# Normalised tiles stored and turned as two f16 parts, and a reordered front, in a gated cross-attention layer with a routed feed-forward

## The chip, the cores and the metric

The kernel runs on one core of one Trainium2 chip. The metric is the device time of one execution in microseconds; the kernel before takes 1980.82 us (median of three runs, 1977.69 to 1983.84).

## The reference, cut to what matters

The input x is 2 batches of 2048 rows of 512. Layer 1 is a cross-attention block without a softmax: because the attention weights are plain products of normalised queries and keys, keys and values can be contracted first, and the kernel does so (mT, and with the output weights Wp, 8 tiles of 128 rows per batch). Layer 2 is a router with 8 experts, each of which takes its 256 best rows of a batch.

```
xa  = x + tanh(g0) * block(layernorm(x), ctx)
      block: Q = LN(x);  q = l2norm(LN1(Q) @ wq);  k, v from LN1(ctx)
             x1 = Q + (q k^T) v @ wo + bo
             x1 + gelu(LN2(x1) @ w1 + b1) @ w2 + b2
z   = layernorm(xa)
s   = softmax(z @ Wg^T)                 # 8 experts
for each expert e, batch b: I = top 256 rows by s[:, e]
      new[I] += s[I, e] * (gelu(z[I] @ W1[e] + b1[e]) @ W2[e] + b2[e])
out = xa + tanh(g1) * new
```

All large products are done in float16 with each operand split into a high and a low part, in three passes (high-high, high-low, low-high), so one f32 product is three f16 products.

## The kernel before, in words

The rows are worked in 32 tiles of 128 rows, four to a chunk, eight chunks. After a prologue come 19 phases: eight dense phases g = 0 to 7, in which the feed-forward of chunk g (hidden, down) runs, and eleven routed phases (items), each with one expert; the first six items take 256 rows, the last five 512. A phase has 32 slots. On TensorE an even slot issues one group of `hidden` (12 products of 512 columns, 256 in the short items), an odd one a group of `down`. Into the slots a list written by hand, `phase_events`, puts the events of other chunks, and each engine walks the same list in its own order, so an event's place is its place in five in-order queues.

The events of a tile j in phase g for the next chunk g+1 are: r, u (statistics on DVE), N and Q (normalise), a (split the normalised tile into two f16 parts: ScalarE the high, DVE the low; SP turns both with a transposing DMA), B and C (the two halves of the query product, 12 matmuls each; ScalarE squares, DVE sums and normalises the heads), d (split and turn the queries), F (24 matmuls with Wp; DVE adds the residual and normalises, POOL applies gain and bias), g (split and turn the result). `START` gives the slot where a tile's events begin. For the previous chunk g-1 they are: Y, y (statistics of the finished rows), Z (make z on DVE, SP stores it to z_scratch in HBM), H (four f32 transposes of z on TensorE, DVE copies the result out of PSUM) and L (four f32 products with the 8 router columns; DVE copies the logits). H and L stand at `ROUTE` and two or three slots behind it. Events that write PSUM outside the main product take the two banks of `pa` in turn.

In the last chunk H and L of its four tiles stand in item 0 (slots 8 to 12). From the logits the top-k search of a batch follows (s1, ex, s2, px, pt, then eight steps kc, k, then th, tt, cp, and lists O, M per expert). POOL gathers an item's rows of z from z_scratch by an indirect DMA; event T then splits a gathered tile (ScalarE high, DVE low) into one shared buffer, t_parts, from which SP turns it.

The prologue prepares keys, values, mT and Wp (events P, t, c, K, V, m, W) and then the four tiles of chunk 0, the front; there the turning is done by TensorE (A, D/E and G, f32 transposes), and DVE adds the low parts. `first_front` gives the order of the front and `prologue_schedule` mixes in W (one f32 product each, split on ScalarE and DVE) and w (the first dense weights, loaded through three staging tiles). X computes the joint statistics of four tiles. A to E share the two banks of `pa`; K, V, m and W rotate through four banks of `py`. F does everything from adding the residual to normalising.

The waits that matter in the steps: `free_bank` (an event waits until the event two before it in the list has left its bank), in `event` of TensorE for L (on H's copy), in `turn_tokens` (on the split) and in `make_z` (on the stores).

Of the kernel before, what the change touches and what calls it, by code (L numbers as in the profile page):

```python
# [82 lines left out]
def first_front():
    order = ("A0 N1 Q1 B0 C0 D0 E0 A1 N2 B1 C1 F0 Q2 D1 E1 A2 N3 B2 C2 G0 F1 Q3 D2 E2 A3 "
             "B3 C3 G1 F2 D3 E3 G2 F3 G3")
    return [(e[0], 0, int(e[1])) for e in order.split()]


def prologue_schedule():
    front = first_front()  # L90

    def upto(name, j):
        n = front.index((name, 0, j)) + 1
        out = front[:n]
        del front[:n]
        return out
# [3 lines left out]
    out += [("K", 1), ("V", 0), ("X", 0), ("V", 1), ("K", 2), ("V", 2)] + upto("C", 0)  # L100
    out += [("m", 0), ("m", 1), ("m", 2), ("m", 3)] + upto("A", 1)
    out += [("W", n) for n in range(4)] + upto("C", 1) + [("W", n) for n in range(4, 8)] + upto("A", 2)
    out += [("W", 8), ("W", 9)] + upto("C", 2) + [("W", 10)] + upto("A", 3) + [("W", 11), ("W", 12)]
    out += upto("C", 3) + [("W", 13)] + upto("G", 1) + [("W", 14), ("W", 15)]
    out += upto("E", 3) + [("X", 1)] + upto("G", 2) + [("w", i) for i in range(3)] + upto("F", 3)
    out += [("w", 3)] + front + [("w", 4), ("w", 5)]
    return out
# [46 lines left out]
def phase_events(g):  # L154
# [82 lines left out]
    if i == 2:  # L237
        put(6, ("th", 1))
        put(7, ("tt", 1))
        put(9, ("cp", 1))  # L240
        lists(2, 1, 11)
        put(17, ("gather", 3))
        lists(0, 1, 18)
# [1644 lines left out]
```

## Time and profile before

| | |
|---|---|
| median of three runs | 1980.82 us (1977.69 to 1983.84) |
| the profiled execution's own time | 1981.99 us |
| its span, first to last instruction | 1980.3 us |
| mean granted clock of TensorE | 0.977 |
| TensorE matmul busy | 1827.4 us, 92% |
| DVE busy | 1274.1 us, 64% |
| ScalarE busy | 679.3 us, 34% |
| POOL busy | 425.2 us, 21% |

The profile is of one execution. Its busy times are sums over stages with different limits, so a step is priced in the stage where it stands. A matmul row of a timeline merges instructions that follow each other; its length includes the last one's way through the array, so what a group costs the engine is the distance to the start of the next row. The granted clock is a share of full speed.

### The profile page before, as it was taken

The page shows a single profiled execution, that of the slowest core. Times are in us where ns is not written, and L with a number is a line of the kernel's source. Part 1 is how long each engine was busy: PE and PEld are TensorE (multiplying, and loading weights), DVE is VectorE, ACT ScalarE, POOL GpSimd, SP SyncE. Part 2 cuts the span into 40 slices and gives each one's busy share as a digit, 9 for nine tenths or more (in the row PEclk, how much of TensorE's full clock was granted, in tenths as well). Part 3 has the DMA queues.
Part 4 walks back from the last instruction along what each step waited for, and adds up shares of the span by engine and source line. Part 5 has one row for each costly group of instructions (what it writes and reads, how often), then busy time and mean ns, then how long its engine had stood idle before and what let it go on. Part 6 is the DMA issues. An engine that isn't in the chain of part 4 may idle for free.

```text
span 1980.3 us, 25749 instructions
## 1 busy us (share of the span) xinstructions
PE 1827.4 (92%) x9588; PEld 911.9 (46%) x9588; DVE 1274.1 (64%) x2951; ACT 679.3 (34%) x1035; POOL 425.2 (21%) x319
## 2 busy tenths in 40 slices
PE   4866899999999999998998999999999999999995
PEld 2432344444444444443443445666666444444442
DVE  7766677776676767767677767678556464554441
ACT  3122333222222222232222234445545444454441
POOL 3222231222322322313212200011221211303012
PEclk9887999999999999999999999999999999999998
DMA  5201343221223221321222245436645545535431
GB/s 197 78 11 70 86 106 80 54 48 49 59 59 96 53 51 52 64 59 38 54 59 48 48 139 170 134 99 192 168 136 129 162 119 152 160 110 151 134 106 22
DMA packets 250716, 188.28 MB, mean 95 GB/s; under 512 B 157587, under 2 KB 204835, under 8 KB 250335
## 3 DMA queue, kind: packets, MB, share of 16 engines
q1 hardware_dynamic: 243422, 169.84, 30.8%
q0 software_dynamic: 7168, 16.78, 4.6%
q8 instruction: 77, 1.26, 0.3%
q14 instruction: 49, 0.39, 0.1%
HBM read 121.57 MB, written 27.26 MB: 75 GB/s over the span
## 4 chain that ended last, share of the span: by engine, by line
PE 67%; DVE 22%; DMA 4%; ACT 3%; issue 2%; POOL 1%; SPq 0%; POOLq 0%; ACTq 0%; DVEq 0%
PE ph L1662 26%; PE py L1697 24%; PE pa L1662 12%; DVE sb_hreg L1480 2%; DMA sb_qreg<-sb_wp 2%; DVE sb_wp L1248 1%; DVE sb_nwt L1112 1%; DVE sb_nwt L1110 1%; PE pa L1742 1%; DVE sb_nwt L1141 1%; DVE sb_qreg L1150 1%; DVE sb_nwt L1114 1%; PE py L1662 1%; DVE sb_qb_xh L1201 1%; ACT sb_hreg L1053 1%
## 5 line engine op out<-in xcount | busy, mean ns | idle before, releaser
L1480 DVE SCALAR_TENSOR_TENSOR sb_hreg<-sb_hreg 128x512 f16<-128x512 f32 (+1 forms) x304 | 213.8, 704 | 358.5 <-ACT sb_hreg L1053 357.5
L1662 PE MATMUL ph<-sb_arena,sb_w 128*128 128x512 f16 (+1 forms) x1920 | 401.2, 360 | 8.7 <-DVE sb_w L1125 7.2
L1697 PE MATMUL py<-sb_w,sb_hreg 128*128 128x512 f16 x1728 | 399.2, 379 | 5.7 <-DVE sb_hreg L1480 5.6
L1697 PE MATMUL py<-sb_wq_wp,sb_hreg 128*128 128x512 f16 x1344 | 313.5, 379 | 13.0 <-DVE sb_hreg L1480 12.9
L1662 PE MATMUL ph<-sb_arena,sb_wq_wp 128*128 128x512 f16 (+1 forms) x1728 | 313.1, 332 | 0.0
L1662 PEld LDWEIGHTS ph<-sb_arena,sb_w 128*128 128x128 f16 x1920 | 187.6, 99 | 198.5 <-issue 16.0
L1697 PEld LDWEIGHTS py<-sb_w,sb_hreg 128*128 128x128 f16 x1728 | 167.5, 99 | 197.4 <-DVE sb_hreg L1480 10.7
L1662 PEld LDWEIGHTS ph<-sb_arena,sb_wq_wp 128*128 128x128 f16 x1728 | 168.5, 98 | 133.2
L1048 ACT ACTIVATE sb_hreg<-ph,sb_b1m 128x256 f32<-128x256 f32 (+1 forms) x176 | 100.1, 569 | 355.1 <-PE ph L1662 355.0
L1044 ACT ACTIVATE sb_hreg<-ph,sb_b1d 128x512 f32<-128x512 f32 x128 | 87.7, 685 | 339.1 <-PE ph L1662 339.0
L1697 PEld LDWEIGHTS py<-sb_wq_wp,sb_hreg 128*128 128x128 f16 x1344 | 129.0, 98 | 162.9 <-DVE sb_hreg L1480 20.1
L1662 PE MATMUL pa<-sb_wq_wp,sb_qreg 128*128 128x512 f16 x672 | 159.7, 397 | 27.9 <-DMA sb_qreg<-sb_wp 24.0
L1662 PE MATMUL pa<-sb_wq_wp,sb_xT 128*128 128x512 f16 x768 | 172.9, 382 | 4.2 <-DVE sb_xT L1135 2.9
L1053 ACT ACTIVATE sb_hreg<-sb_hreg 128x512 f16<-128x512 f32 (+1 forms) x304 | 170.9, 562 | 9.7
L915 POOL TENSOR_TENSOR sb_arena<-sb_arena,sb_gs 128x512 f32<-128x512 f32 x32 | 44.8, 1399 | 485.4 <-DVE sb_arena L1510 485.4
L993 ACT ACTIVATE sb_sq<-pa 128x512 f32<-128x512 f32 x64 | 38.2, 597 | 314.9 <-PE pa L1662 231.5
L866 POOL TENSOR_TENSOR sb_arena<-sb_arena,sb_rows 128x512 f32<-128x512 f32 x32 | 40.5, 1266 | 450.0 <-DVE sb_arena L1219 450.0
L1662 PEld LDWEIGHTS pa<-sb_wq_wp,sb_xT 128*128 128x128 f16 x768 | 75.6, 99 | 98.5 <-issue 9.6
L1662 PEld LDWEIGHTS pa<-sb_wq_wp,sb_qreg 128*128 128x128 f16 x672 | 67.4, 101 | 115.3 <-issue 40.9
L854 POOL TENSOR_TENSOR sb_qb_xh<-sb_qb_xh,sb_rows 128x512 f32<-128x512 f32 x32 | 52.7, 1646 | 226.2 <-DVE sb_qb_xh L1206 226.2
L1485 DVE SCALAR_TENSOR_TENSOR sb_wq_wp<-sb_wp,sb_wq_wp 128x1024 f16<-128x1024 f32 x68 | 88.8, 1306 | 14.6 <-ACT sb_wq_wp L1064 14.4
L1215 DVE SCALAR_TENSOR_TENSOR sb_qb_xh<-pa,sb_qb_xh 128x512 f32<-128x512 f32 x28 | 19.4, 691 | 121.1 <-PE pa L1662 121.1
(233 smaller groups left out, 1932.9 us busy)
## 6 DMA issues: line engine op xcount, KB each, us to landing
sb_wp<-in_L_ffn_W_dram SPq DMA_DIRECT2D x152, 512.0 KB, 4.4
sb_xin<-in_x_dram SPq DMA_DIRECT2D x32, 256.0 KB, 2.6
out_dram<-sb_arena SPq DMA_DIRECT2D x32, 256.0 KB, 2.4
z_scratch<-sb_z SPq DMA_DIRECT2D x30, 256.0 KB, 2.3
sb_z<-in_L_xattn_w_dram SPq DMA_DIRECT2D x22, 256.0 KB, 3.1
sb_rows<-in_L_ffn_b_dram SPq DMA_DIRECT2D x11, 256.0 KB, 5.0
sb_zT<-in_L_xattn_w_dram SPq DMA_DIRECT2D x10, 256.0 KB, 3.3
sb_arena<-in_L_xattn_wk_dram SPq DMA_DIRECT2D x4, 512.0 KB, 8.8
```

Source lines behind the costliest of these rows:

```text
L854: ch(pool.tensor_tensor(xh, xh, g1r, ALU.mult))
L866: pool.tensor_tensor(a, a, tb2r, ALU.add).then_inc(acc_ready, 1)
L915: ch(pool.tensor_tensor(y, y, gs[:, e, at:at + 1].broadcast_to([P, D]), ALU.mult))
L993: act.activation(sq[:, :], bank_for(e), ACT.Square).then_inc(act_aux, 1)
L1044: act.activation(gf[:, s % 2, :], ph[:, s % 2, :], ACT.Gelu, bias=b1d[:, s:s + 1], scale=QK_BACK).then_inc(gelu_done, 1)
L1048: act.activation(gf[:, s % 2, 0:N], ph[:, s % 2, 0:N], ACT.Gelu_apprx_tanh, bias=bias, scale=QK_BACK).then_inc(gelu_done, 1)
L1053: act.activation(hT[:, s % 2, 0, 0:N], gf[:, s % 2, 0:N], ACT.Copy, scale=HS).then_inc(h_high, 1)
L1110: ch(TT(w, y, y, ALU.mult))
L1480: STT(hT[:, i, 1, 0:N], gf[:, i, 0:N], HS, hT[:, i, 0, 0:N], ALU.mult, ALU.subtract).then_inc(h_split, 1)
L1485: STT(lo, raw_up(n), WS, hi, ALU.mult, ALU.subtract).then_inc(mw_lo, 1)
L1662: x = mm(out, lhs(a, k), rhs(b, k), start=(k == 0 and i == 0), stop=(k == n - 1 and i == 2))
L1697: x = mm(py[:, q, :], hT[:, s % 2, a, j * P:(j + 1) * P], w_of(b), start=(s == 0 and i == 0), stop=(s == FT - 1 and i == 2))
```

## The change

Four things change together.

1. *Normalised tiles as two parts.* z is scaled by 64 and split into a high and a low f16 part when it is made (Z: ScalarE copies the high part; new event e: DVE subtracts the low). SP stores the parts (the same 256 KB a tile) and turns them with a transposing DMA into zT. H is gone. L is four times two f16 products on the turned parts, with a router matrix that is also split (wgT with 16 columns); DVE adds the two halves with a small reduction. Gathered tiles are parts already: T on ScalarE and DVE is gone, SP turns the gathered tile itself, and POOL's next gather into that tile waits for the turn.
2. *Other slots.* START, F, g, kc, k, pt and the router events move by a slot or two, both in the dense phases and in items 0 and 2.
3. *The prologue's front* has an order of its own, written out. The second half of m and W8 to W15 come later, X(1) is replaced by r and u, and F is divided into F (add the residual) and f (normalise).
4. *A PSUM bank for each kind of event in the prologue.* A wait is for the bank's last user by name.

```
-START = (0, 5, 11, 16)
-ROUTE = (10, 16, 21, 26)
+START = (0, 6, 11, 16)
+ROUTE = (11, 17, 22, 28)
+FRONT = ("m0 m1 D0 E0 A1 N2 W0 W1 W2 W3 B1 W4 W5 W6 W7 C1 r0 r1 F0 D1 E1 A2 N3 u0 f0 Q2 B2 C2 F1 G0 D2 E2 A3 m2 f1 Q3 B3 C3 F2 G1 "
+         "D3 E3 m3 f2 w0 W8 W9 F3 G2 w1 f3 W10 W11 W12 W13 W14 W15 G3 w2 w3 w4 w5 r2 r3")
...
             put((6, 12, 17, 23)[j], ("Z", g - 1, j))
-            put(ROUTE[j], ("H", g - 1, j))
-            put(ROUTE[j] + 2 + j // 3, ("L", g - 1, j))
+            put((7, 13, 18, 24)[j], ("e", g - 1, j))
+            put(ROUTE[j], ("L", g - 1, j))
...
-            for off, name in ((0, "a"), (2, "B"), (2, "C"), (4, "d"), (7 + j % 2, "F"), (11, "g")):
+            for off, name in ((0, "a"), (2, "B"), (2, "C"), (4, "d"), ((8, 7, 7, 8)[j], "F"), ((11, 10, 10, 11)[j], "g")):
...
-    if 1 <= g < DENSE - 1:
+    if g < DENSE - 1:
         put(1, ("u", g + 1, 1))
...
-            put(5 + j // 2, ("Z", 7, j))
-        put(8, ("H", 7, 0))
-        put(9, ("H", 7, 1), ("L", 7, 0))
...
+            put((5, 6, 10, 11)[j], ("Z", 7, j))
+            put((7, 8, 11, 12)[j], ("e", 7, j))
+            put((11, 12, 14, 15)[j], ("L", 7, j))
+        put(16, ("s1", 1), ("ex", 1), ("s2", 1), ("px", 1))
...
+    PRO_BANK = {"A": ("ph", 0), "G": ("ph", 0), "F": ("ph", 1), "B": ("pa", 0), "C": ("pa", 1), "D": ("py", 2), "E": ("py", 3)}
+        def kv_at(e):
+            return KV[e] % 4 if e[0] not in ("m", "W") else KV[e] % (4 if e[0] == "W" and e[1] >= 10 else 2)
...
             def store_z(c, j):
-                sp.wait_ge(z_ready, 4 * c + j + 1)
+                sp.wait_ge(z_lo, 4 * c + j + 1)
...
+            def turn_z(c, j):
+                if c == CHUNKS - 1 and j == 1:
+                    sp.wait_ge(pe_aux, U["C", c, 3] + 1)
+                elif c == CHUNKS - 1 and j > 1:
+                    sp.wait_ge(pe_aux, U["L", c, j - 2] + 1)
+                elif c or j:
+                    n = 4 * c + j - 1
+                    sp.wait_ge(pe_aux, U["L", n // 4, n % 4] + 1)
+                sp.dma_start_transpose(out=zT_slot(c, j).rearrange("p h k n -> p (h k) n"),
+                                       in_=z_parts(c, j)).then_inc(s_zT[j % 2], 16)
...
-                sp.wait_ge(t_lo, TURN[i, q] + 1)
+                sp.wait_ge(s_g[q], GATHERED[i, q])
...
-                        pool.wait_ge(t_lo, TURN[before, q] + 1)
+                        pool.wait_ge(s_tT[q], GATHERED[before, q])
...
+                elif name == "Z":
+                    c, j = i
+                    act.wait_ge(z_ready, 4 * c + j + 1)
...
+                        act.wait_ge(s_zst[n % 2], z_turn(n // 4, n % 4))
+                        act.wait_ge(s_zT[n % 2], z_turn(n // 4, n % 4))
+                    act.activation(z_parts(c, j)[:, 0:D], z_slot(c, j), ACT.Copy).then_inc(z_hi, 1)
...
+            def z_part(c, j):
+                v.wait_ge(z_hi, 4 * c + j + 1)
+                TT(z_parts(c, j)[:, D:2 * D], z_slot(c, j), z_parts(c, j)[:, 0:D], ALU.subtract).then_inc(z_lo, 1)
...
-                    pe.wait_ge(aux_done, U["H", *i] + 1)
-                    src = zT_slot(*i)
+                    pe.wait_ge(s_zT[j % 2], z_turn(c, j))
+                    src = zT_slot(c, j)
                     for k in range(K):
-                        x = mm(out[:, 0:E], src[:, k, :], wgT[:, k, :], start=(k == 0), stop=(k == K - 1))
+                        mm(out[:, 0:2 * E], src[:, 0, k, :], wgT[:, k, :], start=(k == 0), stop=False, skip_group_check=True)
+                        x = mm(out[:, 0:E], src[:, 1, k, :], wgT[:, k, 0:E], start=False, stop=(k == K - 1), skip_group_check=True)
```

## Rows read from the trace of the kernel before

**Rows 1.** The page's slices: the granted clock in tenths, 40 equal slices.

```profile
PEclk9887999999999999999999999999999999999998
```

**Rows 2.** Windows: stretch, length, busy us (instructions) per engine, granted clock, DMA share, GB/s.

```profile
70.90:191.20 120.30, 83.32 (x354) 42.76 (x353) 77.57 (x205) 26.59 (x46) 28.96 (x22) 0.83 0.13 42
630.00:767.00 137.00, 132.06 (x628) 62.42 (x627) 94.90 (x248) 34.52 (x52) 35.80 (x25) 0.99 0.23 54
637.90:641.30 3.40, 3.39 (x10) 1.25 (x11) 0.57 (x2) 0.00 (x0) 0.00 (x0) 0.58 0.61 154
```

**Rows 3.** TensorE's waits from 330 to 1180: total us, times, longest us.

```profile
PE pa L1662 <- DMA sb_qreg<-sb_wp: 21.2, 9, 3.8
PE pa L1742 <- DVE sb_zT L1442: 4.6, 5, 1.1
PE pa L1662 <- issue: 3.9, 2, 3.0
```

**Rows 4.** Timeline of TensorE, dense phase: start, length, operation, count [idle before].

```profile
616.58 5.34 PE L1662 MATMUL pa<-sb_wq_wp,sb_xT 128*128 128x512 f16 x24
...
637.91 7.03 PE L1662 MATMUL pa<-sb_wq_wp,sb_qreg 128*128 128x512 f16 x24 [3.04 <-issue]
...
657.72 0.60 PE L1655 MATMUL pa<-sb_ident,sb_z 128*128 128x128 f32 x4
658.16 2.75 PE L1697 MATMUL py<-sb_w,sb_hreg 128*128 128x512 f16 x12
...
663.34 0.95 PE L1742 MATMUL pa<-sb_wgT,sb_zT 128*128 128x8 f32 x8
664.15 2.75 PE L1697 MATMUL py<-sb_w,sb_hreg 128*128 128x512 f16 x12
...
692.29 5.34 PE L1662 MATMUL pa<-sb_wq_wp,sb_qreg 128*128 128x512 f16 x24 [0.86 <-issue]
...
774.42 7.03 PE L1662 MATMUL pa<-sb_wq_wp,sb_qreg 128*128 128x512 f16 x24 [3.08 <-DMA sb_qreg<-sb_wp]
```

**Rows 5.** Timeline of TensorE, phase 7: a list's products and the group behind.

```profile
1207.15 0.95 PE L1782 MATMUL pa<-sb_wg_vals,sb_qreg 128*128 128x3 f16 x32
1207.95 2.75 PE L1662 MATMUL ph<-sb_arena,sb_w 128*128 128x512 f16 x12
```

**Rows 6.** SP's issue of a query turn; DMA issues with KB and median us to landing.

```profile
687.96 1.78 SPq L761 DMA_TRANSPOSE sb_qreg<-sb_wp  x1
...
z_scratch<-sb_z SPq DMA_DIRECT2D x30, 256.0 KB, 2.3
...
sb_xT<-sb_wp SPq DMA_TRANSPOSE x28, 3.1
sb_qreg<-sb_wp SPq DMA_TRANSPOSE x28, 4.2
```

**Rows 7.** Timeline of TensorE, prologue: F of tile 0, and hidden(0,0) with hidden(0,1).

```profile
107.38 8.01 PE L1662 MATMUL ph<-sb_wq_wp,sb_qreg 128*128 128x512 f16 x24 [4.00 <-DVE sb_wq_wp L1598]
...
191.18 7.06 PE L1662 MATMUL ph<-sb_arena,sb_w 128*128 128x512 f16 x24 [1.46 <-issue]
```

**Rows 8.** Timeline of DVE, prologue: C of tile 1, F of tile 0.

```profile
100.61 0.69 DVE L1141 TENSOR_REDUCE sb_nwt<-sb_sq 128x8 f32<-128x512 f32 x1 [1.90 <-ACT sb_sq L993]
...
104.84 2.48 DVE L1598 SCALAR_TENSOR_TENSOR sb_wq_wp<-py,sb_wq_wp 128x512 f16<-128x512 f32 x4
115.42 0.69 DVE L1215 SCALAR_TENSOR_TENSOR sb_qb_xh<-ph,sb_qb_xh 128x512 f32<-128x512 f32 x1 [8.10 <-PE ph L1662]
...
116.81 0.69 DVE L1220 BATCH_NORM_STATS2 sb_st<-sb_qb_xh 128x6 f32<-128x512 f32 x1
...
120.45 1.59 DVE L1201 TENSOR_SCALAR sb_qb_xh<-sb_xin,sb_mv,sb_stat 128x512 f32<-128x512 f32 x1
```

**Rows 9.** TensorE's waits from 191.2 to 330, phase 0.

```profile
PE ph L1662 <- DVE sb_w L1125: 7.2, 5, 2.5
```

**Rows 10.** TensorE's waits from 1252 to 1980, the routed phases.

```profile
PE py L1697 <- DVE sb_hreg L1480: 17.1, 26, 1.6
```

More of the change, by code:

```diff
@@ L76 @@
 STEPS = 8
-AUX = {"A", "B", "C", "D", "E", "F", "G", "H", "L", "pt", "k", "tt", "cp", "M"}
+AUX = {"A", "B", "C", "D", "E", "F", "G", "L", "pt", "k", "tt", "cp", "M"}
 AUX_ACT = {"A", "B", "C", "D", "E", "G"}
-START = (0, 5, 11, 16)
-ROUTE = (10, 16, 21, 26)
[L83 to L86, printed above, removed]
-def prologue_schedule():
[L90 to L96, printed above, removed]
+START = (0, 6, 11, 16)
+ROUTE = (11, 17, 22, 28)
+FRONT = ("m0 m1 D0 E0 A1 N2 W0 W1 W2 W3 B1 W4 W5 W6 W7 C1 r0 r1 F0 D1 E1 A2 N3 u0 f0 Q2 B2 C2 F1 G0 D2 E2 A3 m2 f1 Q3 B3 C3 F2 G1 "
+         "D3 E3 m3 f2 w0 W8 W9 F3 G2 w1 f3 W10 W11 W12 W13 W14 W15 G3 w2 w3 w4 w5 r2 r3")
+def prologue_schedule():
     out = [("P", i) for i in range(4)] + [("t", i) for i in range(3)] + [("P", i) for i in range(4, 8)]
     out += [("c", 0), ("K", 0)] + [("P", i) for i in range(8, 12)]
[L100 to L106, printed above, removed]
+    out += [("K", 1), ("V", 0), ("X", 0), ("V", 1), ("K", 2), ("V", 2)]
+    out += [("A", 0, 0), ("N", 0, 1), ("Q", 0, 1), ("B", 0, 0), ("C", 0, 0)]
+    for e in FRONT.split():
+        if e[0] in "mWw":
+            out.append((e[0], int(e[1:])))
+        elif e[0] in "ru":
+            out.append((e[0], 1, int(e[1:])))
+        else:
+            out.append((e[0], 0, int(e[1:])))
     return out
@@ L237, in phase_events @@
     if i == 2:
[L238 to L243, printed above, removed]
+        put(7, ("th", 1))
+        put(8, ("tt", 1))
+        put(10, ("cp", 1))
+        lists(2, 1, 12)
+        put(18, ("gather", 3))
+        lists(0, 1, 19)
         put(25, ("T", 3, 2))
-        put(27, ("T", 3, 3))
+        put(26, ("T", 3, 3))
         lists(1, 1, 25)
@@ L298, in build @@
     out_rows = t["out"].rearrange("b s d -> (b s) d")
-    z_rows = [nc.dram_tensor(f"z_scratch{b}", (S, D), F32, kind="Internal").ap() for b in range(B)]
+    z_rows = [nc.dram_tensor(f"z_scratch{b}", (S, 2 * D), F16, kind="Internal").ap() for b in range(B)]
     wp_rows = nc.dram_tensor("wp_scratch", (P, 8192), F16, kind="Internal").ap()
@@ L548, in build @@
         n_hi, n_lo, s_nT = sem("xn_high"), sem("xn_split"), sem("xn_turned")
-        t_hi, t_lo, s_tT = sem("token_high"), sem("token_split"), sem("token_turned")
+        z_hi, z_lo = sem("z_high"), sem("z_split")
+        s_zT = [sem(f"z_turned{j}") for j in range(2)]
+        s_tT = [sem(f"token_turned{q}") for q in range(4)]
         s_wst = sem("wp1_stored")
@@ L642, in build @@
         KV = {e: n for n, e in enumerate(kv_list())}
+        def kv_at(e):
+            return KV[e] % 4 if e[0] not in ("m", "W") else KV[e] % (4 if e[0] == "W" and e[1] >= 10 else 2)
+        BEFORE, user = {}, {}
+        for name, *i in PRO:
+            es = {"c": [("c", n) for n in range(3)], "K": [("K", i[0], h) for h in range(2)],
+                  "V": [("V", i[0], h) for h in range(2)]}.get(name, [(name, *i)])
+            for e in es:
+                if e in KV or e in U:
+                    at = ("py", kv_at(e)) if e in KV else PRO_BANK[name]
+                    BEFORE[e] = user.get(at)
+                    user[at] = e
         KV_ACT = {e: n for n, e in enumerate(e for e in kv_list() if e[0] in ("t", "K", "W"))}
@@ L938, in _ @@
             pool.memset(mT[:, :, :, :].rearrange("p b c n -> p (b c n)"), 0.0).then_inc(s_mz, 1)
-            for e in first_front():
-                event(*e)
+            for e in PRO:
+                if e[0] in ("N", "Q", "f") and e not in (("N", 0, 0), ("Q", 0, 0)):
+                    event(*e)
             norm_affine(1, 0)
@@ L1705, in event @@
                 out = bank_for(e)
[L1706 removed]
+                if e in PRO:
+                    after_user(BEFORE[e])
+                else:
                     free_bank(e)
[L1708 to L1709 removed]
                 if name == "A":
@@ L1858, in _ @@
                     i = g + 1 - DENSE
-                    pe.wait_ge(s_tT, 16 * TURN[i, turn_tiles(i)[-1]] + 16)
+                    for q in turn_tiles(i):
+                        pe.wait_ge(s_tT[q], GATHERED[i, q])
                 if g + 1 < PHASES:
```

125 lines of the change are left out of this document (59 added, 66 removed).

## The prediction

> **What bounds the kernel now.** I read the slices, then the windows, then TensorE's waits, then one dense phase instruction by instruction, then the prologue. The granted clock is lowest in the second to fourth of 40 slices and all but full from there on [rows 1], and the windows say why: from 70.9 to 191.2 us, in the front of chunk 0, TensorE is busy 83.3 of 120.3 us at a mean clock of 0.83, while a dense phase (630 to 767) has it busy 132.1 of 137.0 at 0.99 [rows 2]. So there are two regimes: a prologue held by a chain over four engines, and a body held by TensorE itself, where each matmul taken away comes off the end. What is left idle in the body from 330 to 1180 us is mostly waiting for the turned queries, 21.2 + 3.9 us, and 4.6 us for the copy of the turned z [rows 3].
>
> **The dense phases.** One period is 136.5 us (the F of tile 0 starts at 637.91 and at 774.42 [rows 4]). Working upward: 32 hidden and down groups of 2.59, four B and C pairs and four F of 5.18, four H, four L, and waits.
>
> *Router on TensorE.* An H runs 0.60 but holds TensorE 0.44 (657.72 to 658.16); an L holds it 0.81 (663.34 to 664.15) [rows 4]. The new L is eight f16 products with 16 and 8 columns; the nearest row, a list of 32 f16 products with 3 columns, holds it 0.80, so 0.025 each [rows 5] and 0.20 for an L. Per tile 0.44 + 0.81 - 0.20 = 1.05, per phase 4.2 us. Bounds: 0.6 per L if f16 gained little (2.6 a phase), nothing for L (5.0).
>
> *Waits in front of F.* Tile 0: B and C start at 616.58 and end near 621.8, the queries' turn lands 4.2 us after issue [rows 6], and F starts at 637.91 after 3.04 idle [rows 4]. The chain C to F is so 16.1 us, and the five groups between give 12.95. F moves from slot 7 to slot 8, one group later: 15.54, which leaves 0.5. With the wait its tail goes: that F took 7.03 instead of 5.34, and the window behind it (637.9 to 641.3) had a granted clock of 0.58, mostly the lower level [rows 2]; 1.7 us. The F of tile 2 waited 0.86 [rows 4]: its turn was issued at 687.96 [rows 6], landed 4.2 later, and nothing of that chain moves; H and most of L, which had filled the gap (0.44 + 0.61), are gone, so it waits about 1.9, 1.0 more. Tile 1 comes a slot closer to its C and just fits (0 to 1.5); the F of tile 3 keeps six slots. The x turn of tile 1 moves from slot 5 to 6, behind the ScalarE copy of z: I charge 0.5 before its B. The L of tile 3 no longer waits for a DVE copy (4.6 us in five waits, 0.9 each [rows 3]): it sits four slots behind its own turn.
>
> Sum per phase: 4.2 + 2.5 + 1.7 + 0.9 - 1.0 - 0.5 - 0.3 (tile 1) = 7.5, call it 8 with the search phases, whose first wait is 3.8 [rows 3]. Six phases (1 to 6): 48 us. Bounds 5 and 9.5 a phase: 30 to 57. Phase 7 has neither B, C nor F and gains only the router's 4 us.
>
> *What is added and hidden there.* Per tile one ScalarE copy, one DVE subtraction (in the place of the DVE copy of H, of the same size) and on SP one more turn of 256 KB behind the store. Both are done four slots, over 10 us, before L asks. ScalarE now stands at Z until DVE has made z; behind it wait a gelu and, at slot 6, the x copy charged above; the gelu is needed three slots later. On SP the new pair stands before the next load of x and before the query turn two slots on, with 10.4 us of F, B and C between them. The small reduction in place of the logit copy costs DVE a tenth or two.
>
> A row and a rule differ here: a 256 KB turn lands in 3.1 us, the plain store of 256 KB in 2.3 [rows 6]. The Trainium skill, Advanced Engine Details and Errata, section X-Bar Transpose (TRN2), says that "TRN2 transpose DMAs are as fast as regular DMAs"; by that the two waits of item 0 below would be 0.8 shorter each and the whole sum about 1.6 us lower.
>
> **The prologue.** Up to the C of tile 0 nothing moves. Then m0, m1 (two of four), D, E, A, eight W through two banks, and B and C of tile 1 among them: walking PE, ScalarE and DVE with the same durations I get the normalisation of tile 1 done at about 108, against 104.84 now [rows 8]. But its F now follows C without waiting for the four last W (107.38 after 4.00 idle before, 8.01 long at the lower clock [rows 7]), D/E and A have banks of their own, and DVE becomes the one engine that is never free. Its steps have prices: C's sum and normalisation 100.61 to 104.84, 4.2; F 1.4 (115.42 to 116.81); f 3.6 (116.81 to 120.45) [rows 8]; each split of a product 0.6 to 0.7; u0 24 small instructions of 0.2, 4.9. In the new order behind 108:
> r0 r1 1.7, F0 1.4, D1 E1 1.3, A2 N3 1.1, u0 4.9, f0 3.6, Q2 B2 1.2, wait for the second square 0.9, C2 4.2: 20.3.
> F1 1.4, G0 0.6, D2 E2 1.3, A3 0.6, m2 0.9, f1 3.6, Q3 B3 1.2, wait 0.9, C3 4.2: 14.7.
> F2 1.4, G1 0.6, D3 E3 1.3, m3 0.9, f2 3.6, w0 0.6, W8 W9 1.3, F3 1.4, G2 0.6, w1 0.6, f3 3.6, W10 to W15 3.7, the hops to G3 1.8: 21.4.
> That is 164.4. DVE instructions that fall beside POOL's run longer (the one at 120.45 took 1.59 [rows 8], about 1.0 more than its like); three such, and hidden(0,0) starts at 167.5 instead of 191.18 [rows 7]: 23.7 us earlier. The joint statistics X1 are gone from this stretch (they are r and u now), and u1 moves on into slot 1 of phase 0.
> Given back: behind G3 stand w2 to w5, r2 and r3 on DVE before chunk 1's first N, and the 2 MB store of WP1 lands only then; ScalarE holds its x copy for both. I charge 3.5. Net 20. Bounds: 27 if nothing is given back, 8 if the chain stays bound by ScalarE hops.
>
> **Phase 0** waits 7.2 us for dense weights [rows 9]; its first F saves a wait, which those loads take up: 0, between 5 gained and 4 lost.
>
> **Item 0** (the first routed phase) routes the last four tiles in half-length slots. It saves 4.2 on TensorE. But store and turn of a tile, 2.3 and 3.1 [rows 6], must land before tiles 2 and 3 may reuse the two slots, and the third turn is held for the first L: I charge two waits of about 3, net 2 lost (4 gained to 6 lost). The top-k of batch 1 starts two slots later and its lists one; the gather that follows has seven slots.
>
> **Routed phases.** 32 ScalarE copies and 32 DVE splits of gathered tiles go, turns read the gathered tile. TensorE waits 17.1 us there for the split of h [rows 10], but the waits that I followed stand behind weight conversions and a split slowed beside POOL, not behind those copies: 2 gained, 0 to 10.
>
> **Sum.** 48 + 4 + 20 + 0 - 2 + 2 = 72. The profiled execution took 1981.99 (span 1980.3), so 1910; it stands 1.2 us over the median of the three runs, 1980.82, so 1909.
>
> **Rivals.**
> - *The front hands it back* (chance 0.17). Phase 0 is held by its weight loads, through three staging tiles, and by the late WP1 store; u1 lies in its first slots. Then most of the 20 returns as waits and the body alone counts: about 1926. For it: the 7.2 us of [rows 9]. Against: the loads are issued earlier too.
> - *The routed phases were held by the removed copies* (0.08): the 17.1 us mostly go, 1895. Against: the longest of the waits I followed had a conversion in front.
> - *The new turns delay the old ones* (0.05), the other side. If a z turn is issued less than 3 us ahead of a query turn, it starts 3.1 later: tiles 0, 1 and 2 wait 3.1 more each, tile 3 0.9, and the first three then exceed the 3.0 after which the clock had fallen, 1.7 each: 15.3 a phase, 92 in six, 2001. It decides from 12 us a phase on, two tiles and their clock. For it: SP issues in order, and DVE reaches a split many microseconds late (the turn at 687.96 came 11 us behind its C). Against: at least two slots and an F, B, C between the two turns.
> The Trainium skill, DMA: Bandwidth & Descriptors, section Two DMAs through the same engine are not ordered, says that in one queue descriptors start in order but are pipelined; by it such a delay would be a part of 3.1, and the rival less than its 92.
> - *L waits for its turn after all* (0.05): the change does not take the router off TensorE's path. Each of 28 L waits 1 to 2 us: 42 back, 1951.
>
> **Chances.** The forecast, 0.65, with 1892 to 1928 as its own range. Two runs of this kernel within about 0.3% are no difference. Faster 0.94 (all but the third rival, with something for a mishap I did not see), same 0.02, slower 0.04. All gaining bounds at once would be 57 + 4 + 27 + 5 + 4 + 10 = 107, which is 1874, and all losing ones 30 + 4 + 8 - 4 - 6 = 32, which is 1949; they are not likely together, and the rivals lie beyond the losing side more than beyond the other, so the range is 1882 to 1950.
>
> **What would show it.** hidden(0,0) near 168; no idle above 1 us and no 7 us F at tile 0 of phases 1 to 6; idle near 2 us at tile 2; a phase period of 128 to 129; L in 0.2; no L waiting in phases 1 to 7 and two waits in item 0. Wrong would be idle in front of many L, query turns landing later than 4.2 after issue, or a phase 0 that lasts over ten microseconds longer.

## The result, and the profile after

The changed kernel takes 1935.72 us (median of four runs, 1932.0 to 1936.15) against 1981.59 before: a ratio of 0.9766, 95% interval 0.9746 to 0.9786. That is 46 us less, not the 72 forecast: inside the range of 1882 to 1950, but outside 1892 to 1928, the forecast's own. The profiled execution has a span of 1934.4, against 1980.3; with 1936.15 it is the longest of its four.

The starts of hidden(g,0) in TensorE's timelines cut both traces into the same stretches:

| stretch | before | after | difference | forecast |
|---|---|---|---|---|
| prologue, to hidden(0,0) | 191.2 | 171.7 | -19.5 | -23.7 |
| phase 0 | 141.9 | 152.8 | +10.9 | +3.5 (given back) |
| phase 1 | 136.6 | 131.4 | -5.2 | -8 |
| phases 2, 3, 4 | 136.6, 136.5, 136.6 | 129.7, 129.6, 129.7 | -6.9 each | -8 each |
| phases 5, 6 (with the search) | 141.0, 140.1 | 137.0, 137.0 | -4.0, -3.1 | -8 each |
| phase 7 | 91.8 | 88.0 | -3.8 | -4 |
| items 0 and 1 | 97.5 | 97.7 | +0.2 | +2 |
| items 2 to the end | 630.6 | 629.9 | -0.8 | -2 |

The page's slices of the granted clock after, against [rows 1]: the fourth is at 9 instead of 7, the second and third stay at 8.

```profile
PEclk9889999999999999999999999999999999999998
```

Windows after: the front, phase 0, a dense phase (against [rows 2]) and phase 5. Columns: stretch, its length, busy us (instructions) of PE, PEld, DVE, ACT, POOL, granted clock, DMA share, GB/s.

```profile
69.00:171.70 102.70, 79.87 (x356) 41.90 (x355) 78.73 (x199) 25.08 (x44) 28.96 (x22) 0.92 0.08 24
171.70:324.50 152.80, 134.56 (x576) 57.16 (x577) 107.22 (x246) 51.22 (x83) 38.72 (x26) 0.94 0.37 98
585.60:715.20 129.60, 125.58 (x609) 56.86 (x608) 94.93 (x245) 36.57 (x56) 35.63 (x24) 1.00 0.36 82
844.90:981.90 137.00, 129.56 (x628) 58.94 (x627) 106.94 (x264) 39.33 (x59) 38.06 (x28) 0.99 0.27 60
```

The front's clock rose from 0.83 to 0.92. The dense phase now runs at the full 2.4 GHz, but 4.0 of its 129.6 us are still idle. The timeline of TensorE after says where (phase 3; start, length, operation, count, [idle before <- what ended it]; the last two rows are phases 5 and 6). It answers to [rows 4].

```profile
616.66 5.34 PE L1692 MATMUL pa<-sb_wq_wp,sb_qreg 128*128 128x512 f16 x24
623.00 5.34 PE L1692 MATMUL pa<-sb_wq_wp,sb_xT 128*128 128x512 f16 x24 [0.99 <-DMA sb_xT<-sb_wp]
...
635.94 0.17 PE L1770 MATMUL pa<-sb_wgT,sb_zT 128*128 128x16 f16 x1
...
636.12 0.17 PE L1771 MATMUL pa<-sb_wgT,sb_zT 128*128 128x8 f16 x1
636.15 2.75 PE L1692 MATMUL ph<-sb_arena,sb_w 128*128 128x512 f16 x12
...
642.55 5.34 PE L1692 MATMUL pa<-sb_wq_wp,sb_qreg 128*128 128x512 f16 x24 [1.06 <-issue]
...
668.19 5.34 PE L1692 MATMUL pa<-sb_wq_wp,sb_qreg 128*128 128x512 f16 x24 [1.97 <-DVE sb_logit L1472]
...
886.49 6.82 PE L1692 MATMUL pa<-sb_wq_wp,sb_xT 128*128 128x512 f16 x24 [2.66 <-DMA sb_xT<-sb_wp]
...
1023.48 8.28 PE L1692 MATMUL pa<-sb_wq_wp,sb_xT 128*128 128x512 f16 x24 [3.29 <-DMA sb_xT<-sb_wp]
```

F of tile 0 (616.66) no longer waits and takes 5.34. An L runs from 635.94 to 636.15. New are the 0.99 in front of B of tile 1 and the 1.06 in front of F of tile 1; F of tile 2 waits 1.97 where it waited 0.9. (The row at 668.19 names VectorE, but its turn was issued at 663.77 and lands 4.3 later; that is what came last.) In phases 5 and 6 B of tile 1 waits 2.66 and 3.29, and the group behind then runs partly at the lower clock.

The waits of TensorE after, from 313 to 1135, against [rows 3]; from 171 to 325, against [rows 9]; and from 1206 to 1935, against [rows 10]:

```profile
PE pa L1692 <- DMA sb_qreg<-sb_wp: 13.1, 9, 2.0
PE pa L1692 <- DMA sb_xT<-sb_wp: 9.9, 6, 3.3
PE pa L1692 <- DVE sb_logit L1472: 3.5, 2, 2.0
...
PE ph L1692 <- DVE sb_w L1150: 9.1, 4, 3.9
...
PE pa L1692 <- DMA sb_xT<-sb_wp: 3.1, 2, 2.2
...
PE py L1727 <- DVE sb_hreg L1508: 18.3, 24, 2.7
PE pa L1770 <- DMA sb_xT<-sb_xn: 1.9, 2, 1.5
PE pa L1770 <- DMA sb_zT<-sb_z: 0.6, 1, 0.6
```

The routed phases keep their waits for the split of h: 18.3 against 17.1. The DMA issues after (KB, median us to landing) speak against the rival with the new turns: the old turns land as soon as before [rows 6], and no query turn is waited for longer than 2.0.

```profile
sb_wp<-in_L_ffn_W_dram SPq DMA_DIRECT2D x152, 512.0 KB, 4.4
sb_xin<-in_x_dram SPq DMA_DIRECT2D x32, 256.0 KB, 2.8
...
z_scratch<-sb_z SPq DMA_DIRECT2D x30, 256.0 KB, 2.3
...
sb_zT<-sb_z SPq DMA_TRANSPOSE x30, 3.2
sb_xT<-sb_wp SPq DMA_TRANSPOSE x28, 3.1
sb_qreg<-sb_wp SPq DMA_TRANSPOSE x28, 4.3
```

A turn of z takes 3.2 us where the plain store of the same 256 KB takes 2.3. The Trainium skill, Advanced Engine Details and Errata, section X-Bar Transpose (TRN2), says that transposing transfers are as fast as plain ones; this pair of rows differs. But a query turn, which moves 512 KB, lands after 4.3 us and a plain weight load of 512 KB after 4.4, and a plain load of 256 KB of x takes 2.8, so these rows do not show the page wrong: "A row and a rule differ here" in the prediction set a turn beside a quick plain transfer.

The prologue after, TensorE, against [rows 7]: F of tile 0 starts 6.3 us earlier, without a wait and at full clock; hidden(0,0) starts at 171.72.

```profile
101.06 5.34 PE L1692 MATMUL ph<-sb_wq_wp,sb_qreg 128*128 128x512 f16 x24
...
171.72 5.34 PE L1692 MATMUL ph<-sb_arena,sb_w 128*128 128x512 f16 x24 [1.62 <-DVE sb_wp L1628]
```

What stays to be explained are some 26 us: phase 0, the short gain of the dense phases, and most of all phases 5 and 6.

### The profile page after: what moved, and what is told of

It reads as the page before. It is cut to its first block, busy times and chain, and to the rows that moved or that the text cites. A ratio compares the mean times of both kernels' runs of the same rounds, so it can differ in the third digit from the quotient of the medians.

```text
span 1934.4 us, 25499 instructions
## 1 busy us (share of the span) xinstructions
PE 1790.6 (93%) x9460; PEld 872.9 (45%) x9460; DVE 1265.3 (65%) x2945; ACT 679.0 (35%) x1035; POOL 430.8 (22%) x319
## 4 chain that ended last, share of the span: by engine, by line
PE 62%; DVE 25%; DMA 5%; ACT 3%; issue 2%; POOL 1%; SPq 0%; POOLq 0%; ACTq 0%; DVEq 0%
PE py L1727 25%; PE ph L1692 24%; PE pa L1692 10%; DVE sb_hreg L1508 3%; DMA sb_qreg<-sb_wp 2%; DVE sb_wp L1277 2%; DVE sb_nwt L1137 2%; DVE sb_nwt L1135 2%; DVE sb_nwt L1166 1%; DVE sb_qreg L1175 1%; DVE sb_nwt L1139 1%; ACT sb_hreg L1078 1%; DMA sb_xT<-sb_wp 1%; DVE sb_qb_xh L1226 1%; PE py L1692 1%
## 5 line engine op out<-in xcount | busy, mean ns | idle before, releaser
L1692 PE MATMUL pa<-sb_wq_wp,sb_xT 128*128 128x512 f16 x768 | 181.0, 394 | 20.0 <-DMA sb_xT<-sb_wp 13.0
L1692 PE MATMUL pa<-sb_wq_wp,sb_qreg 128*128 128x512 f16 x672 | 151.3, 382 | 19.8 <-DMA sb_qreg<-sb_wp 15.0
L878 POOL TENSOR_TENSOR sb_qb_xh<-sb_qb_xh,sb_rows 128x512 f32<-128x512 f32 x32 | 60.2, 1880 | 241.4 <-DVE sb_qb_xh L1231 241.4
L1513 DVE SCALAR_TENSOR_TENSOR sb_wq_wp<-sb_wp,sb_wq_wp 128x1024 f16<-128x1024 f32 x68 | 88.3, 1299 | 14.8 <-ACT sb_wq_wp L1089 14.8
L1516 DVE SCALAR_TENSOR_TENSOR sb_wq_wp<-sb_wp,sb_wq_wp 128x1024 f16<-128x1024 f32 x68 | 84.0, 1236 | 0.0
```

Source lines behind the costliest of these rows:

```text
L878: ch(pool.tensor_tensor(xh, xh, g1r, ALU.mult))
L1513: STT(lo, raw_up(n), WS, hi, ALU.mult, ALU.subtract).then_inc(mw_lo, 1)
L1516: STT(lo, raw_down(n), WS, hi, ALU.mult, ALU.subtract).then_inc(mw_lo, 1)
L1692: x = mm(out, lhs(a, k), rhs(b, k), start=(k == 0 and i == 0), stop=(k == n - 1 and i == 2))
```

## The experiments

All are timed against the kernel before on the same chip; it took 1981.6 to 1983.8 us in these rounds, so a microsecond or two between two kernels says little. The phases are those of one profiled execution. "Phase 3" stands for phases 2 to 4, which lie within half a microsecond of it but for x1_early (133.6 in phase 2, 130.2 in phase 4), x1_early_f2 (139.3 in phase 2), router_only (130.5 in both) and before_d_first (135.6, 135.5).

| kernel | median us | ratio to before, 95% interval | phase 0 | phase 3 | phases 5, 6 |
|---|---|---|---|---|---|
| changed | 1935.72 | 0.9766 (0.9746 to 0.9786) | 152.8 | 129.6 | 137.0, 137.0 |
| x1_early | 1936.88 | 0.9773 (0.9760 to 0.9786) | 148.9 | 131.8 | 135.0, 134.7 |
| x1_early_f2 | 1983.22 | 0.9998 (0.9987 to 1.0008) | 158.6 | 137.0 | 143.2, 139.9 |
| old_places | 1937.12 | 0.9775 (0.9762 to 0.9787) | 146.0 | 131.8 | 138.3, 134.9 |
| old_front | 1953.32 | 0.9855 (0.9840 to 0.9869) | 152.1 | 129.6 | 135.1, 135.7 |
| d_first | 1910.21 | 0.9636 (0.9623 to 0.9649) | 147.9 | 126.5 | 133.2, 130.8 |
| d_first_x1 | 1896.27 | 0.9565 (0.9552 to 0.9578) | 141.7 | 125.9 | 132.0, 128.6 |
| phase0_old | 1928.50 | 0.9727 (0.9714 to 0.9741) | 148.2 | 129.6 | 135.6, 135.6 |
| router_only | 1958.97 | 0.9893 (0.9874 to 0.9911) | 145.9 | 132.1 | 135.8, 134.6 |
| before_d_first | 1975.18 | 0.9962 (0.9949 to 0.9975) | 141.1 | 133.8 | 142.0, 138.3 |
| pool_waits | 1909.93 | 0.9634 (0.9608 to 0.9661) | 149.1 | 126.5 | 134.7, 130.8 |

**x1_early: the x of tile 1 at its old places.** My first theory: the new places put tile 1's x chain behind y and z.

```
-                    put(b + off, (name, g + 1, j))
+                    put(5 if (name, j) == ("a", 1) else b + off, (name, g + 1, j))
-                put(START[j + 1] - 3, ("N", g + 1, j + 1))
-                put(START[j + 1] - 3 + (j > 0), ("Q", g + 1, j + 1))
+                put((2, 8, 13)[j], ("N", g + 1, j + 1))
+                put((2, 9, 14)[j], ("Q", g + 1, j + 1))
```

> N, Q and a of tile 1 go back to slots 2, 2 and 5; all else is the changed kernel. Theory (the x turn of tile 1 is issued late, because its copy and its second part stand behind y, make_z and the z copy, in phase 0 behind the dense loads of slot 5, in phases 5 and 6 behind the compare): B of tile 1 no longer waits its 1.0 us in phases 2 to 4, its 2.7 and 3.3 us in phases 5 and 6, and no group there runs at the lower clock; phases 2 to 4 fall from 129.6 to 128 to 128.6, phases 5 and 6 from 137.0 to 131 to 134, phase 0 from 152.8 to 145 to 149: in all 1912 to 1924 against 1935. Rival one (phase 0 is long because of what the new front leaves for it): phase 0 stays above 151 and the whole is 1922 to 1929. Rival two (the queue of the transposing DMAs is fuller and lands late): B of tile 1 goes on waiting and the whole is above 1930.

Half right and, in time, a miss: no B of tile 1 waits any more, and nothing is gained (1936.9, where 1912 to 1924 was expected; only phase 0 came into its range). TensorE in its phase 3:

```profile
644.10 7.03 PE L1692 MATMUL pa<-sb_wq_wp,sb_qreg 128*128 128x512 f16 x24 [2.09 <-issue]
...
671.40 5.34 PE L1692 MATMUL pa<-sb_wq_wp,sb_qreg 128*128 128x512 f16 x24 [1.95 <-DVE sb_logit L1472]
```

The 0.99 went over to F of tile 1 (1.06 to 2.09), which in phases 2 and 3 now also runs 7.03. While B waited, VectorE had finished f of tile 0; with B on time, the sums over B and C start behind f, and the query is ready no sooner. So the x chain was one wait of two, and the other, the query chain from C to F, had to be found.

**x1_early_f2: F of tile 2 a slot later as well.** A part of one line, beside the lines of x1_early:

```
...
-((8, 7, 7, 8)[j], "F"), ((11, 10, 10, 11)[j], "g")
+((8, 7, 8, 8)[j], "F"), ((11, 10, 11, 11)[j], "g")
...
```

> As x1_early, and F and g of tile 2 a slot later (19 and 22). Theory: F of tile 2 waits 2.0 us in each of the phases 1 to 6 because the query turn lands 4.3 us after its issue; a slot of about 4 us later it has landed, and 1.5 to 2.0 us a phase go: 1901 to 1914, some 10 us under x1_early. Rival: the wait goes over to F of tile 3 or to the turn of tile 2's normalised rows, that now starts later: within 3 us of x1_early.

Neither: 46 us slower than x1_early. In the list of slot 18, F of tile 2 had stood ahead of B and C of tile 3; at slot 19 it stands behind them. Its 5.2 us had covered the x turn of tile 3:

```profile
695.66 7.51 PE L1692 MATMUL pa<-sb_wq_wp,sb_xT 128*128 128x512 f16 x24 [4.62 <-DMA sb_xT<-sb_wp]
...
707.60 5.35 PE L1692 MATMUL pa<-sb_wq_wp,sb_qreg 128*128 128x512 f16 x24 [1.84 <-DVE sb_qreg L1175]
```

Now B waits 4.62 and runs 7.51, and F still waits 1.84, though no longer for its turn: VectorE has yet to empty the bank of C (L1175). A slot is a place in an order, and who stands ahead is part of it.

**old_places: all places of the tiles as before, the rest changed.** The second pair is a part of one line:

```
-START = (0, 6, 11, 16)
+START = (0, 5, 11, 16)
...
-((8, 7, 7, 8)[j], "F"), ((11, 10, 10, 11)[j], "g")
+(7 + j % 2, "F"), (11, "g")
...
```

> The changed kernel with START and the offsets of F and g as they were (tile 1 from slot 5, F at 7 or 8 behind a tile's start, g at 11). Theory: F of tile 0 waits 2.9 us again and runs 7.0 us long, so phases 2 to 4 keep only the router's gain of 4.2 us each (132 to 133 against 136.5 before and 129.6 after); phase 0 and phases 5 and 6 gain 4 to 8 and 2 to 4 from the earlier x of tile 1: 1933 to 1942 in all. Rival (the places bring nothing, the router is the whole gain): phases 2 to 4 at 130 or less and the whole under 1928.

As the theory had it in the main: the new places win 2 us in a plain phase (131.8 to 129.6; F of tile 0 waits again), and lose 5 to 7 in phase 0 (6.8 here, 4.6 in phase0_old below). In all they bring 1.4 us, inside the intervals: nothing, beside the new front. Phase 5, forecast to gain 2 to 4 by the old places, takes 138.3 instead: F of tile 0 waits 3.78 there and runs 7.91. TensorE in phase 3, F of tiles 0 and 2:

```profile
615.16 6.70 PE L1692 MATMUL pa<-sb_wq_wp,sb_qreg 128*128 128x512 f16 x24 [3.03 <-issue]
...
668.22 5.34 PE L1692 MATMUL pa<-sb_wq_wp,sb_qreg 128*128 128x512 f16 x24 [1.93 <-DVE sb_logit L1472]
```

**old_front: the prologue's order as before, the banks as changed.** The old function for the order comes back in place of FRONT, with an f behind each F.

```
-FRONT = ("m0 m1 D0 E0 A1 N2 W0 W1 W2 W3 B1 W4 W5 W6 W7 C1 r0 r1 F0 ...
+    order = ("A0 N1 Q1 B0 C0 D0 E0 A1 N2 B1 C1 F0 f0 Q2 D1 E1 A2 N3 B2 C2 G0 F1 f1 Q3 ...
-    if g < DENSE - 1:
+    if 1 <= g < DENSE - 1:
         put(1, ("u", g + 1, 1))
```

> The changed kernel with the prologue's order of the kernel before; the banks stay as changed, and statistics of group 1 are taken at one go in the prologue again. Theory (the front's gain of 19.5 us is handed back to one half in phase 0): hidden(0,0) starts at 189 to 192, phase 0 takes 145 to 148 instead of 152.8, the whole is 1947 to 1951. Rival (phase 0 is long for the places of tile 1 alone): phase 0 stays at 151 to 153 and the whole is 1953 to 1956. Rival (the front costs phase 0 all of its 10.9): phase 0 at 142, the whole 1943 to 1946.

My half-and-half falls, and the rival "places" stands: phase 0 takes 152.1 with the old front too. The front is worth 17.6 us (1953.3 to 1935.7), and from router_only to old_places 21.9; next to nothing of it comes back in phase 0. Phases 1, 5 and 6 are 1.3 to 1.9 us shorter here than in the changed kernel, but that is not the front: the plan there is the same and the waits nearly so, and only the group behind them ran shorter (F of tile 2 in phase 1 waits 1.99 in both and takes 5.34 here, 7.03 there); phase0_old, with the new front, has them short too.

**d_first: the query ahead of the next tile's normalisations.** What x1_early left open is the query chain. In the trace of the changed kernel its last step on VectorE, the subtraction that makes the second part, stands three times in this stretch of phase 3 (tiles 0, 1 and 2); the row at 660.04 is a normalisation of the next tile just ahead of it:

```profile
610.33 1.22 DVE L1277 TENSOR_TENSOR sb_wp<-sb_qreg,sb_wp 128x1024 f16<-128x1024 f32 x1
...
635.88 2.23 DVE L1277 TENSOR_TENSOR sb_wp<-sb_qreg,sb_wp 128x1024 f16<-128x1024 f32 x1
...
660.04 1.49 DVE L1226 TENSOR_SCALAR sb_qb_xh<-sb_xin,sb_mv,sb_stat 128x512 f32<-128x512 f32 x1
661.45 2.29 DVE L1277 TENSOR_TENSOR sb_wp<-sb_qreg,sb_wp 128x1024 f16<-128x1024 f32 x1
```

The same instruction takes 1.22 us for tile 0 and 2.2 to 2.3 for tiles 1 and 2, where N and Q of the next tile have just set GpSimd to work. At tile 0 GpSimd is at work too (first row below), but there its own step takes 3.25 instead of some 1.3, with VectorE's 1.22 inside it: the delay falls on the one or the other.

```profile
609.44 3.25 POOL L878 TENSOR_TENSOR sb_qb_xh<-sb_qb_xh,sb_rows 128x512 f32<-128x512 f32 x1 [13.02 <-DVE sb_qb_xh L1231]
...
659.60 1.65 POOL L878 TENSOR_TENSOR sb_qb_xh<-sb_qb_xh,sb_rows 128x512 f32<-128x512 f32 x1 [3.98 <-DVE sb_qb_xh L1231]
661.32 1.34 POOL L880 TENSOR_TENSOR sb_qb_xh<-sb_qb_xh,sb_rows 128x512 f32<-128x512 f32 x1
662.62 2.25 POOL L884 TENSOR_TENSOR sb_qb_xh<-sb_qb_xh,sb_rows 128x512 f32<-128x512 f32 x1
```

The edit moves N and Q behind d:

```
-                put(START[j + 1] - 3, ("N", g + 1, j + 1))
-                put(START[j + 1] - 3 + (j > 0), ("Q", g + 1, j + 1))
+                put((3, 10, 15)[j], ("N", g + 1, j + 1))
+                put((3, 11, 16)[j], ("Q", g + 1, j + 1))
```

> The changed kernel with N and Q of tiles 2 and 3 behind the d of the tile before (slots 10 and 11, 15 and 16, instead of 8 and 9, 13 and 14). Theory (what F of tiles 1 and 2 waits for is the second part of the query, which stands on VectorE behind the next tile's two normalisations and then runs 2.2 us instead of about 1.3 beside GpSimd): the query turns are issued 2 to 3 us earlier behind their C, F of tile 1 waits under 0.4 us instead of 1.06 and F of tile 2 under 0.5 instead of 1.97; phases 2 to 4 fall from 129.6 to 126.6 to 127.8, B of tile 1 still waits 1.0; in all 1914 to 1925 against 1936. Rival (the wait goes one place on, as it did when x of tile 1 went first): B of tiles 2 and 3 waits 1 to 3 us for its x turn, which now starts later; phases 2 to 4 stay at 129 to 131 and the whole at 1930 to 1942.

25 us faster than the change (1910.2), by the theory and 4 us below its range. A plain phase takes 126.5; phase 0 wins 4.9 as well, and not by this step, which takes 1.2 there in the changed kernel too. From 313 us to the end of the dense phases the only large waits left are those for x:

```profile
PE pa L1692 <- DMA sb_xT<-sb_wp: 10.0, 6, 3.3
PE pa L1777 <- DVE sb_qreg L1175: 1.7, 1, 1.7
```

**d_first_x1: both.**

```
+                    put(5 if (name, j) == ("a", 1) else b + off, (name, g + 1, j))
+                put((2, 10, 15)[j], ("N", g + 1, j + 1))
+                put((2, 11, 16)[j], ("Q", g + 1, j + 1))
```

> d_first with N, Q and a of tile 1 at slots 2, 2 and 5 as well. Theory: with no wait left at B of tile 1 nor at F of tiles 1 and 2, a phase is 125.6 to 127 (129.65 less 0.99, 1.06 and 1.97), phase 0 145 to 149, phases 5 and 6 130 to 133: 1898 to 1912. Rival (the x turns of tiles 2 and 3 become the bound): phases 2 to 4 at 128 to 131, 1920 to 1935.

It takes 1896.27 us, 2 below its range and ahead of both kernels, and phase 0 is back at 141.7 with the new front. In its phase 3 TensorE is busy all but 0.5 us:

```profile
567.10:693.00 125.90, 125.39 (x609) 57.03 (x608) 93.16 (x245) 36.52 (x56) 33.50 (x24) 1.00 0.37 84
```

So the early x, worth nothing by itself, is worth 14 us once the query is early too. The 0.5 us left is F of tile 0, which waits 0.44: with N and Q of tile 1 back at slot 2 the subtraction of tile 0 runs long again. Holding GpSimd there was not tried.

```profile
592.14 2.29 DVE L1277 TENSOR_TENSOR sb_wp<-sb_qreg,sb_wp 128x1024 f16<-128x1024 f32 x1
```

**pool_waits: place or neighbour?** d_first moved two instructions out of the query's way and GpSimd's work with them. Here VectorE's order stays as changed and only GpSimd is held:

```
                 pool.wait_ge(normed, 4 * c + j + 1)
+                if c and j > 1:
+                    pool.wait_ge(q_lo, 4 * (c - 1) + j)
```

> The changed kernel; only GpSimd waits, ahead of the affine steps of N of tiles 2 and 3, until the second part of the query of the tile before is made. VectorE's order stays as changed. Theory (most of the delay that d_first took away is VectorE beside GpSimd: the query's second part takes 2.2 instead of 1.2 us, the second normalisation 1.5 instead of 0.5): that part takes 1.2 to 1.3 us for tiles 1 and 2, F of tile 1 waits under 0.4 and F of tile 2 0.2 to 1.2 us; phases 2 to 4 at 126.7 to 128.2, the whole 1914 to 1926. Rival (it was the place in VectorE's order, two more instructions ahead): F of tile 2 waits 1.5 to 2 as before, phases 2 to 4 at 129 to 130, the whole 1930 to 1937. Rival (x of tiles 2 and 3 then comes late): their B waits 1 us or more, and the whole is 1930 or above.

The neighbour, all of it: 1909.93, the time of d_first, and again 4 us below the range. GpSimd's first step for tile 2 starts 14.3 us behind B of tile 1 instead of 10.9, and no B of tiles 2 or 3 waits for it. The query's last step takes 1.22 us for every tile (the last row is the group of 24 of them with busy us and mean ns; the mean was 1718 in the changed kernel; lines stand two further down here):

```profile
625.01 1.22 DVE L1279 TENSOR_TENSOR sb_wp<-sb_qreg,sb_wp 128x1024 f16<-128x1024 f32 x1 [0.25 <-ACT sb_wp L1042]
...
648.61 1.22 DVE L1279 TENSOR_TENSOR sb_wp<-sb_qreg,sb_wp 128x1024 f16<-128x1024 f32 x1
...
L1279 DVE TENSOR_TENSOR sb_wp<-sb_qreg,sb_wp 128x1024 f16<-128x1024 f32 x24 | 29.3, 1222 | 2.8 <-ACT sb_wp L1042 2.8
```

The Trainium skill, GPSIMD Engine Reference, section Specifications, says that GpSimd's way to SBUF is shared with VectorE, with contention for VectorE instructions with two SBUF inputs or in a two-port mode. The slowed instruction has two SBUF inputs; the runs agree, and give the size, 1.0 us.

**phase0_old: the old places in phase 0 alone.** The second pair is a part of one line, and N and Q follow start too:

```
...
-            b = START[j]
+            start = START if g else (0, 5, 11, 16)
+            b = start[j]
...
-((8, 7, 7, 8)[j], "F"), ((11, 10, 10, 11)[j], "g")
+((8, 7, 7, 8)[j] if g else 7 + j % 2, "F"), ((11, 10, 10, 11)[j] if g else 11, "g")
...
```

> The changed kernel, with the places of the kernel before in phase 0 alone (tile 1 from slot 5, F at 7 or 8 behind a start, g at 11). Theory (phase 0 is long for its places: with all the old places it took 146.0, with the old front alone 152.1): phase 0 takes 145 to 147.5, all other phases stay within 0.5 us: 1927 to 1931. Rival (what the old places win in phase 0 comes back at phase 1, whose first turns are issued there): phase 1 at 133 to 136 and the whole at 1932 to 1937.

7.2 us faster than the change, as forecast in the whole, but not in its parts: phase 0 lies a little above its range (148.2), 4.6 less, and phases 1, 5 and 6, which were to stay within 0.5, are 1.3 to 1.7 shorter (129.7, 135.6, 135.6) with the plan and the waits of the changed kernel. What differs there is how long the group behind a wait ran.

**router_only: without the new front and the new places of the tiles.** What stays of the change is the router on two-part tiles, the banks and the new slots of the search and of item 0. The edits of old_places and old_front together, of which the first lines are:

```
-START = (0, 6, 11, 16)
+START = (0, 5, 11, 16)
+def first_front():
...
```

> The changed kernel with the prologue's order and all places of tiles 0 to 3 as they were; of the change stay the normalised tiles in two f16 parts, the router's f16 products and the banks. Theory (the three parts add up, and the places bring nothing in all): phases 2 to 4 take 132.0 to 132.5 against 136.5 before, 4.0 to 4.5 less each, phase 7 3 to 4 less, phase 0 142 to 145, hidden(0,0) at 190 to 193: 1952 to 1957. Rival (the router's gain needs the new places, or the new front): 1960 or more. Rival (the places cost on their own): under 1950.

A plain phase takes 130.5 or 132.1; the whole lies 2 us above my range, its runs from 1953.0 to 1961.9, and phase 0 1 above (145.9). So the parts are 23 us for the router with what stays beside it, and 23 for front and places together. Taken with the front first they bring 21.9 and 1.4 (over old_places), with the places first 5.6 and 17.6 (over old_front): the places are worth nothing only beside the new front.

**before_d_first: the same move on the kernel before.**

```
-                put(START[j + 1] - 3, ("N", g + 1, j + 1))
-                put(START[j + 1] - 3 + (j > 0), ("Q", g + 1, j + 1))
+                put((2, 9, 15)[j], ("N", g + 1, j + 1))
+                put((2, 10, 16)[j], ("Q", g + 1, j + 1))
```

> The kernel before, with N and Q of tiles 2 and 3 behind the d of the tile before (slots 9 and 10, 15 and 16); nothing of the change. Theory (it is the change's shorter and moved phases that left F of tiles 1 and 2 with too little time, before only F of tile 2 waited 0.9 us, and F of tile 0 3.0 us, which this leaves alone): 0.7 to 1.0 us in each of phases 0 to 6 and a little at phases 5 and 6: 1972 to 1979 against 1982. Rival (the order on VectorE cost the kernel before as much as the changed one): 1955 to 1966.

As forecast in the whole: 6.8 us. Phases 2 and 4 win 1.0 and 1.1; phases 1 and 3 win 2.8 and 2.7, as F of tile 0 there ran 5.34 behind the wait of 3.0 to 3.1 that it keeps, which is luck. The slow query step was there before, at tiles 0 and 2 but not at tile 1 (phase 3 of the kernel before):

```profile
631.27 2.28 DVE L1248 TENSOR_TENSOR sb_wp<-sb_qreg,sb_wp 128x1024 f16<-128x1024 f32 x1
657.23 1.23 DVE L1248 TENSOR_TENSOR sb_wp<-sb_qreg,sb_wp 128x1024 f16<-128x1024 f32 x1
685.64 2.29 DVE L1248 TENSOR_TENSOR sb_wp<-sb_qreg,sb_wp 128x1024 f16<-128x1024 f32 x1
```

At tile 0 it is part of the wait of 3.0 in front of F. At tile 2 it cost only 0.9, since H and a longer L gave the query its time. With tile 1 a slot later the change turned tiles 0 and 1 round: N and Q of tile 1 moved from slot 2 to 3, and tile 0's step takes 1.22; d of tile 1 moved from slot 9 to 10, behind N and Q of tile 2, and its step takes 2.23, with a slot less ahead of its F.

## Why the prediction was right, and where it was not

**The router: right.** 0.44 + 0.81 - 0.21 per tile is 4.2 a phase. router_only takes 4.4 from a plain phase (136.5 to 132.1); in the phases of 130.5, F of tile 0 also escaped the lower clock.

**F of tile 0 and L: right.** Phase 2 of the kernel before waited 3.08 in front of F of tile 0, 0.91 in front of F of tile 2 and 1.06 in front of L of tile 3. The 3.08 and the 1.69 of slow clock behind it are gone in phases 2 to 4, and so is the 1.06. The 0.5 that was to be left at F of tile 0 is missing because tile 0's step on VectorE became 1 us shorter, which I had not foreseen: x1_early and d_first_x1, where it takes 2.28 again, show the 0.5 (0.43 to 0.52 in phases 1 to 4). No L waits in phases 1 to 7 but for tenths. The rival that L waits for its turn falls.

**The losses in a phase: mis-sized.** "The x turn of tile 1 moves from slot 5 to 6: I charge 0.5" measured 0.99, and "Tile 1 comes a slot closer to its C and just fits (0 to 1.5)", charged at 0.3, measured 1.06. F of tile 2 was right (1.0 charged, 1.06 measured). With these the sum closes: 4.16 + 3.08 + 1.69 + 1.06 - 0.99 - 1.06 - 1.06 = 6.88, and the phase lost 6.9. Behind both F terms stands one thing that I had a sign of and did not price: I noted that the query turn of tile 2 came 11 us behind its C, and took the C-to-F chain of 16.1 as given. A step of it, slowed by GpSimd, was there for the taking, as pool_waits shows; at tile 1 it was the change that made it slow.

**Phases 5 and 6: the term "call it 8 with the search phases" failed.** They gained 4.0 and 3.1. I looked at the search's waits before, not at where its compare would stand: at slot 6 of phase 6 it is now between make_z and the x part of tile 1, whose B waits 3.29 and then runs 8.28. In phase 5 the search's first copy stands there on VectorE (slot 5), and B waits 2.66. Part of the loss is this one execution: in old_front and phase0_old, with the same places, the phases take 135.1 to 135.7, as B runs 5.34 and 7.03 behind much the same waits. Against those, x1_early, which takes the x out from behind, gets back no more than 0.1 to 1.0, since its F of tiles 0 and 1 then wait, and d_first 1.9 to 4.9.

**Phase 0: "0, between 5 gained and 4 lost" failed**, by 10.9, or by 7.4 if the 3.5 charged to the front as given back is counted here. The forecast named a phase 0 over ten microseconds longer as a sign against it, and it came; but the rival to which it belonged, that the front hands its gain back, falls with old_front (152.1 without the new front). 6.8 of it are the places (old_places): at slot 6 the x split of tile 1 stands on ScalarE behind a weight split of slot 5, which starts only at 210.48 when its load is in, and its turn is issued at 213.70, 42.0 behind hidden(0,0), where it came 34.2 behind before (first row after, second before):

```profile
213.70 1.23 SPq L777 DMA_TRANSPOSE sb_xT<-sb_wp  x1
```

```profile
225.35 1.23 SPq L754 DMA_TRANSPOSE sb_xT<-sb_wp  x1
```

With B late, the 9.1 us of waits for weights and a clock of 0.94 follow. The other 4.0 stand in router_only already (145.9), with the old front and the old places: TensorE idles 12.6 us there against 12.2 before, but the clock is 0.95 against 0.98, as the groups behind the same waits run longer (F of tile 0 6.93 behind 2.72 of idle, 5.34 behind 2.73 before). Why stays open. Early x and early query together bring phase 0 from 152.8 to 141.7.

**The front: right in its mechanism, 4 short.** hidden(0,0) at 171.7 against 167.5 forecast; net worth 17.6 to 21.9 against 20. Of the 3.5 charged as given back, old_front shows 0.8 in phase 0.

**Routed phases and item 0: right in size.** No gain from the removed copies, as the term of 2 already had it; the rival of 0.08 falls. Item 0 waits three times for turns, 0.6, 0.4 and 1.5, where I charged two of 3.

So the terms for the router, F of tile 0, L and the front were right, and no rival came. The forecast as a sum was not: its own range of 1892 to 1928 missed by 8 us, and the time lies nearer to the 1926 of the first rival, though not for its cause. What was missing are waits that the change made worse, mostly on two chains of small work, the x and the query of the tiles, and lower clock behind them.

## What to carry to other kernels

When a phase is shortened, ask of every operand which chain makes it and how much room it had: the removed work may have been its cover. Chains that meet at one engine are not worth the sum of their parts: freeing one brought nothing, the other 25 us, both 39. And compare the durations of one and the same instruction along a phase: twice the time beside another engine's work is a wait that no list of waits shows.
